# First FFN batch begun in the cross-attention's tail, clearing in pieces, first maxima in two bank pairs, roots inside the steps, a float16 shift tile

### Which function is being tuned?

```python
# x: 4 batches x 512 tokens x 128
x = x + L0_attn(layernorm(x))
x = x + L0_xattn(ctx_1024, layernorm(x), mask)      # 16 heads of 64; keys: 77 of ctx and 512 of x
x = x + L0_ffn(layernorm(x))
x = x + L1_attn(layernorm(x))                       # 16 heads of 8, causal, alibi
x = x + L1_xattn(layernorm(x), ctx_1024, ctx_1024)
x = x + L1_ffn(layernorm(x))                        # 32 experts, top 6

# L0_ffn
x_prev = concatenate([zeros((B, 1, C)), x[:, :-1, :]], axis=1)
xr = mu_r * x + (1.0 - mu_r) * x_prev
xk = mu_k * x + (1.0 - mu_k) * x_prev
r = sigmoid(einsum('btc,dc->btd', xr, W_r))
k_act = square(relu(einsum('btc,dc->btd', xk, W_k)))
out = r * einsum('btc,dc->btd', k_act, W_v)
```

### What does the change do?

It has these parts. (1) The normalised batch 0 is made inside the cross-attention's last steps, and its turning and its four FFN products stand around the last denominators; a table load for the sigmoid stands there too. (2) The last denominators take the 77-key chunk straight from the exponents with two more products, and no longer from GpSimd's last addition. (3) The alibi rows are made in the cross-attention's prologue; the clearing of a_kbd and a_v is cut into 12 and 8 pieces. (4) VectorE no longer repeats the statistics of batch 3, and squares batch 0 before its first roots. (5) The first nine maxima alternate between two pairs of banks. (6) The roots for batches 1 to 3 are taken two pieces a step in L1_attn's first seven steps. (7) In those 96 steps the weighing of values stands ahead of the maxima and the side product. (8) The cross-attention's shift tile is float16, and is turned by a product with a float16 identity. Six tiles move or share room.

```diff
-        hn0 = sb(top, "hn0", [P, NT, D])
-        wm = sb(top, "wm", [P, 4, P])
+        early = sb(top, "early", [P, 2, NT, D])
+        hn0, wm = early[:, 0], early[:, 1]
...
+        al = sb(top, "al", [P, AG, T])
+        hs0 = sb(top, "hs0", [P, T + 1])
...
-            NM = sb(ctx, "x1_nm", [P, 2, NT, P])
+            NM = sb(ctx, "x1_nm", [P, 2, NT, P], F16)
...
-            for j in range(4):
+            for j, bank in enumerate((W0, W0 + 1, SIDEB, PVB)):
                 items[("spread", PAIRS - 4 + j)] = len(order)
-                order.append((("spread", PAIRS - 4 + j), j))
...
                 nc.gpsimd.memset(NM[:], 0.0).then_inc(nm_zero, 1)
+                pool.wait_ge(normed, 1)
+                nc.gpsimd.iota(al[:, AG - 1, :], pattern=[[1, T]], base=0, channel_multiplier=0,
+                               allow_small_or_imprecise_dtypes=True).then_inc(al_made, 1)
+                pool.wait_ge(al_made, 1)
+                for g in range(AG):
+                    if g == AG - 1:
+                        pool.wait_ge(al_made, g + 1)
+                    nc.gpsimd.tensor_scalar(al[:, g, :], al[:, AG - 1, :], aslope[:, g:g + 1], None, ALU.mult
+                                            ).then_inc(al_made, 1)
                 for pair in range(PAIRS):
-                    for c in range(1, XCH):
+                    for c in range(1, XCH - (pair == PAIRS - 1)):
                         k = rows_of[c]
...
-                            nc.vector.memset(R[:, 0:1], 0.0).then_inc(next_scaled, 1)
+                            nc.vector.memset(hs0[:, 0:1], 0.0).then_inc(next_scaled, 1)
...
+                    if b == B - 1 and s in (34, 35, 36, 37):
+                        t = s - 34
+                        if t == 0:
+                            act.wait_ge(next_scaled, 1)
+                        ins = nc.scalar.activation(hn0[:, t, :], xall[:, t, :], ACT.Identity, bias=rs2[:, 0, t:t + 1],
+                                                   scale=rs[:, 2, t:t + 1])
+                        if t == NT - 1:
+                            ins.then_inc(next_by_act, 1)
...
-                act.wait_ge(next_scaled, 1)
-                for t in range(NT):
-                    nc.scalar.activation(hn0[:, t, :], xall[:, t, :], ACT.Identity, bias=rs2[:, 0, t:t + 1],
-                                         scale=rs[:, 2, t:t + 1])
+                act.wait_ge(next_turned, 1)
+                nc.scalar.copy(hs0[:, 1:T + 1], psum[:, S0, :]).then_inc(next_by_act, 1)
+                nc.scalar.activation(rs[:, 3, 0:1], gamma, ACT.Sigmoid)
...
                         pe.wait_ge(nm_ready, n + 1)
-                        ins = turn(bank_of(x), lambda t: NM[:, n % 2, t, :])
+                        for t in range(NT):
+                            ins = mm(o[:, t * P:(t + 1) * P], NM[:, n % 2, t, :], identh[:])
...
-                    pe.wait_ge(sum_done, 8 * (g + 1))
+                    final = g == GROUPS - 1
+                    pe.wait_ge(sum_done, 8 * (g + 1) - final)
                     if g % 2 == 0 and g >= 2:
                         pe.wait_ge(den_inv, 2 * g)
                     for e in range(2):
                         for i in range(2):
                             j = 2 * e + i
                             ins = mm(psum[32 * j:32 * j + 32, DENB, :], den_rows[:, g % 2, :],
-                                     acc[:, (2 * g + i) % 3, e, :], start=g % 2 == 0, stop=g % 2 == 1)
+                                     acc[:, (2 * g + i) % 3, e, :], start=g % 2 == 0,
+                                     stop=g % 2 == 1 and not (final and i == 1))
+                    if final:
+                        for e in range(2):
+                            j = 2 * e + 1
+                            ins = mm(psum[32 * j:32 * j + 32, DENB, :], den_rows[0:C, 1, :],
+                                     pr[0:C, XCH - 1, e, :], start=False)
                     ins.then_inc(den_made, 1)
 
...
                 weigh(STEPS - 1)
+                pe.wait_ge(next_by_act, 1)
+                pe.wait_ge(exp_done, 2 * STEPS)
+                turn(S0, lambda t: hn0[:, t, :]).then_inc(next_turned, 1)
                 denominators(GROUPS - 1)
+                pe.wait_ge(next_by_act, 2)
+                pe.wait_ge(next_scaled, 1)
+                for bank, w in ((S0, 2), (S0 + 1, 0)):
+                    mm(psum[:, bank, :], wm[:, w, :], hs0[:, 1:T + 1], stop=False)
+                    mm(psum[:, bank, :], wm[:, w + 1, :], hs0[:, 0:T], start=False)
                 pe.wait_ge(max_taken, XCH * PAIRS)
-                pe.wait_ge(exp_done, 2 * STEPS)
+                pe.wait_ge(o_kept, PAIRS)
                 for j in range(4):
                     make_side(("spread", PAIRS - 4 + j))
                 for j in range(4):
...
-                if s == 2 and g % AG == 0 and b + 1 < B:
+                if s == 2 and g % AG == 1 and b + 1 < B:
                     return ("h", b + 1)
...
+            def max_bank(i):
+                return S0 if i < AHEAD and i % 2 else W0
...
-                nc.gpsimd.iota(jr[:], pattern=[[1, T]], base=0, channel_multiplier=0,
-                               allow_small_or_imprecise_dtypes=True).then_inc(f_al, 1)
-                pool.wait_ge(f_al, 1)
-                nc.gpsimd.tensor_scalar(al[:, 0, :], jr[:], aslope[:, 0:1], None, ALU.mult).then_inc(f_al, 1)
-                nc.gpsimd.memset(kbd[:], 0.0).then_inc(a_kz, 1)
-                for g in range(1, AG):
-                    nc.gpsimd.tensor_scalar(al[:, g, :], jr[:], aslope[:, g:g + 1], None, ALU.mult).then_inc(f_al, 1)
-                nc.gpsimd.memset(va[:], 0.0).then_inc(f_al, 1)
-                pool.wait_ge(f_al, AG + 2)
+                for g in range(3):
+                    for j in range(4):
+                        nc.gpsimd.memset(kbd[:, g, j, :], 0.0).then_inc(a_kz, 1)
+                for i in range(2):
+                    for t in range(NT):
+                        nc.gpsimd.memset(va[:, i, t], 0.0).then_inc(f_al, 1)
+                pool.wait_ge(f_al, 2 * NT)
...
                 norm_half(2)
-                for t in range(NT * (B - 1), NT * B):
-                    ins = nc.vector.bn_stats(stats[:, t, :], xall[:, t, :])
-                link(ins)
+                square_k(0)
                 all_coefs(link, NT * (B - 1), NT * B)
                 norm_half(3)
-                square_k(0)
...
-                for i in range(NI):
+                for i in range(AHEAD):
                     take_max(i)
-                keep_side(("v", 0))
-                all_coefs(link, NT, NT * B)
-                nc.vector.memset(rs[:, 1, 0:1], 0.0).then_inc(a_scaled, 1)
-                for i in range(NI, AHEAD):
-                    take_max(i)
+                    if i == NI - 1:
+                        keep_side(("v", 0))
+                pieces = coefs(link, NT, NT * B)
 
                 for n in range(STEPS):
                     g, s = divmod(n, NI)
...
-                    if s == 4 and g < len(parts):
-                        low(g)
+                    if s == 4 and 2 <= g < 2 + len(parts):
+                        low(g - 2)
...
+                    if n < 7:
+                        next(pieces, None)
+                        next(pieces, None)
+                        if n == 6:
+                            nc.vector.memset(rs[:, 1, 0:1], 0.0).then_inc(a_scaled, 1)
...
-                keep_h(0)
+                positive_k(0)
                 norm_half(1)
+                gate_r(0)
+                keep_h(1)
                 norm_half(2)
                 norm_half(3)
-                positive_k(0)
-                gate_r(0)
-                keep_h(1)
                 positive_k(1)
                 gate_r(1)
...
-                    if s == 1 and g % AG == 0 and g // AG + 1 < B:
+                    if s == 1 and g % AG == 1 and g // AG + 1 < B:
                         normalise(g // AG + 1, range(NT))
...
+                    M0 = max_bank(i)
+                    if i == 1:
+                        pe.wait_ge(f_kk, B)
+                        pe.wait_ge(f_rk, B)
+                    if i >= AHEAD:
                         pe.wait_ge(a_mt, i)
+                    elif i >= 2:
+                        pe.wait_ge(a_mt, i - 1)
                     if m == 0:
                         pe.wait_ge(a_ql, g + 1)
...
-                turn_h(0)
-                receive(0)
                 turn_h(1)
                 value_f(0)
                 receive(1)
...
                         pe.wait_ge(a_kv, kept(("v", 0)))
-                        pe.wait_ge(f_rk, B)
+                        pe.wait_ge(a_mt, AHEAD - 1)
                         pe.wait_ge(f_added, B)
                     scores(n)
+                    if s <= 1 and g >= 1:
+                        values(g - 1, 2 + s)
+                    if s in (3, 5):
+                        values(g, (s - 3) // 2)
                     if n + AHEAD < STEPS:
                         max_item(n + AHEAD)
```

(70 more changed lines are left out.)

### What did one profiled run look like?

How to read it: one execution, slowest core, us unless ns; L and a number is a source line. 1 busy time by engine, 2 the same in 40 slices (tenths; PEclk the granted TensorE clock), 3 DMA queues, 4 the chain that set the end, 5 groups by cost and what they waited for, 6 DMA issues and landing times. The chain is left out here.

```text
span 1219.3 us, 17546 instructions
## 1 busy us (share of the span) xinstructions
PE 1059.4 (87%) x6162; PEld 427.0 (35%) x6162; DVE 790.9 (65%) x1602; ACT 622.8 (51%) x1085; POOL 532.3 (44%) x374
## 2 busy tenths in 40 slices
PE   3679999999999999999675889898768886699997
PEld 2223333232323233332232344343335454344443
DVE  6875574656465655583466777676459886856665
ACT  5345554555455545453233665656527654444553
POOL 5216655555665656575420212121227442145554
PEclk9699999999999999999787999999969899889999
DMA  4000000000000000000110000000000000000000
GB/s 155 1 1 1 1 1 1 1 1 1 1 1 1 1 1 1 1 1 1 73 42 5 12 11 9 10 10 9 6 1 1 1 1 1 0 1 10 10 1 18
DMA packets 10850, 12.35 MB, mean 10 GB/s; under 512 B 2005, under 2 KB 9739, under 8 KB 10507
## 3 DMA queue, kind: packets, MB, share of 16 engines
q1 hardware_dynamic: 10763, 11.22, 2.9%
HBM read 8.07 MB, written 1.05 MB: 7 GB/s over the span
## 5 line engine op out<-in xcount | busy, mean ns | idle before, releaser
L600 POOL TENSOR_TENSOR x_acc<-x_acc,x_p 128x1024 f32<-128x1024 f32 (+1 forms) x96 | 226.1, 2355 | 87.4 <-ACT x_p L827 86.2
L677 DVE TENSOR_REDUCE x_pm<-psum 128x2 f32<-128x1024 f32 x128 | 156.6, 1225 | 125.3 <-PE psum L69 125.0
L827 ACT ACTIVATE x_p<-psum 128x512 f32<-128x512 f32 x256 | 138.9, 595 | 159.9 <-PE psum L69 159.9
L69 PE MATMUL psum<-x_p,x_v 128*64 128x512 f32 (+1 forms) x640 | 173.8, 620 | 0.0
L1286 DVE TENSOR_REDUCE a_nm<-psum 128x2 f16<-128x768 f32 (+1 forms) x96 | 101.1, 1053 | 62.0 <-PE psum L69 61.4
L600 POOL TENSOR_TENSOR x_acc<-x_p 128x1024 f32<-128x1024 f32 x32 | 75.2, 2350 | 150.2 <-ACT x_p L827 150.2
L1178 POOL TENSOR_SCALAR_AFFINE_SELECT a_p<-a_p 128x512 f32<-128x512 f32 x64 | 40.9, 639 | 220.4 <-ACT a_p L1462 220.4
L2094 POOL TENSOR_TENSOR moe_hl<-moe_hm,moe_hh 128x512 f16<-128x512 f32 x68 | 79.1, 1163 | 118.6 <-ACT moe_hh L2220 118.6
L1462 ACT ACTIVATE a_p<-psum 128x1024 f32<-128x1024 f32 (+1 forms) x96 | 84.5, 880 | 90.0 <-PE psum L69 88.9
L1779 POOL TENSOR_TENSOR x_e<-x_e,x_ge 128x462 f32<-128x462 f32 (+1 forms) x48 | 50.4, 1057 | 56.8 <-ACT x_e L1909 53.7
L2130 DVE TENSOR_TENSOR moe_th<-psum,moe_sg 128x512 f32<-128x512 f32 x64 | 44.2, 690 | 47.3 <-PE psum L69 47.3
(11 more groups left out here) (383 smaller groups left out, 2220.3 us busy)
## 6 DMA issues: line engine op xcount, KB each, us to landing
ffn_gu<-in_gate_up SPq DMA_DIRECT2D x1, 2176.0 KB, 8.7
a_kbd<-a_kg SPq DMA_DIRECT2D x64, 32.0 KB, 1.8
ffn_dn<-in_down SPq DMA_DIRECT2D x1, 1088.0 KB, 11.1
xall<-in_x SPq DMA_DIRECT2D x4, 256.0 KB, 3.6
out<-xall SPq DMA_DIRECT2D x4, 256.0 KB, 2.3
wT<-in_square SPq DMA_DIRECT2D x1, 704.0 KB, 7.2
xw<-in_L_xattn_Wq SPq DMA_DIRECT2D x1, 512.0 KB, 6.6
xw<-in_L_xattn_Wk SPq DMA_DIRECT2D x1, 512.0 KB, 7.5
```

The source lines that it names most:

```text
L69: return nc.tensor.matmul(o, lhsT, rhs, start=start, stop=stop, skip_group_check=True)
L600: nc.gpsimd.tensor_tensor(dst, first, pr[0:k, c, :, :], ALU.add).then_inc(sum_done, 1)
L677: ins = nc.vector.tensor_reduce(pm[:, g, c, k::2, 0], psum[:, w:w + 2, :], AX.X, ALU.max)
L827: nc.scalar.activation(pr[0:k, c, e, :], psum[0:k, S0 + e, :], ACT.Exp, bias=mcol[0:C, b:b + 1] if c == NT else 0.0).then_inc(exp_done, 1)
```

### How long did it take before?

| what | us |
|---|---|
| median of three runs | 1223.11 |
| the profiled execution: its time, and its span | 1221.03, 1219.3 |
| mean granted TensorE clock | 0.951 |
| busy: PE, DVE, ACT, POOL | 1059.4, 790.9, 622.8, 532.3 |
| L0_xattn: last additions on POOL (three) | 577.66 to 584.98 |
| last denominators on PE, and their reciprocal on DVE | 585.03 to 586.97, 587.09 to 590.45 |
| last statistics of x in that block, and the first work of the next | 601.89, 602.71 |
| POOL: clearing of a_kbd (one memset, 128x6144) | 604.92 to 610.20 |
| FFN of batch 0: turning hn, copy ffn_h, products on PE | 602.73, 603.86, 604.50 to 610.40 |
| first maxima of L1_attn on PE, first scores of its step 0 | 643.67, 665.83 |

### What did the forecast say?

Between two stages no engine is full and TensorE's granted clock is below one, so the chain's latency sets the time. Gains 12 + 9 - 2 + 4 + 3 = 26 us give about 1197, rounded up to 1198 us, range 1189 to 1207.

### Faster or slower?

New time over old: 0.975, so faster.

The changed kernel takes 1192.40 us (median of four runs, 1190.78 to 1193.28) beside 1223.09 us for the kernel before (1221.59 to 1223.35, four runs): a ratio of 0.975, 95% interval 0.9736 to 0.9764. The profiled execution took 1193.28 us, with a span of 1191.2 us, where the kernel before had 1219.3: the span fell by 28.1 us.

A forecast was written before the change was run, and what follows sets the result against it.

The forecast's parts named there:

- The tail and the FFN's start: From the cross-attention's last denominators to L1_attn's first normalisation: it should come near 617.5, not 629.16, 12 us sooner.
- the denominators that no longer wait for GpSimd: In the cross-attention's tail: the last denominators, no longer waiting for GpSimd, end about 1 us sooner.
- What stood ahead of the square: FFN's start: batch 0's square came at 615.73 behind turning, copy, products, statistics, roots, table load; should come near 605.5.
- The clearing: FFN's start: VectorE's first root operation, 4.32 us, ended with GpSimd's one clearing; in pieces most of that goes.
- The first maxima: Start of L1_attn: with two pairs and no roots there, nine reductions take about 10.5 us, not 19: minus 9.
- The roots in the steps: L1_attn's first steps: the roots moved there return in seven busy steps and cost plus 2 us.
- values ahead of the maxima: L1_attn's steps: values placed first fill part of TensorE's 10.4 us of waits for the maxima: minus 4 us.
- The float16 shift: Cross-attention: turning takes about 0.5 us in each of 16 shifts, in float16 about half, on a full engine: minus 3.
- The way to the other side: L1_attn's 96 steps: side products last start exponents late, 0.35 us each, costing 34 us: about 1235 us; slower had 0.03.

### Why was the prediction right, and where it was not?

The kernel fell from 1223.09 to 1192.40 us, by 30.7 us. The main cause is that at two places engines no longer stood waiting for one another. The first is the stretch from the cross-attention's end to L1_attn's first normalisation, which fell from 27.27 to 15.52 us; the second is the stretch from L1_attn's first maxima to its first scores, which fell from 22.16 to 12.61. The prediction named both and said 1198 us. With one part put back at a time, the whole kernel took 9.1 us longer with one pair of PSUM banks for the first nine maxima, about 7.7 with the square of batch 0 behind the roots (from runs that lie wide, 1198.03 to 1205.51), 5.5 with one memset for each clearing, 3.2 with the FFN products of batch 0 back in their block, and 2.9 with a float32 shift tile. The roots are VectorE's chain of small operations that makes one over the square root of a variance.

- **The tail and the FFN's start, 12 us predicted.** The two measured 3.0 and 11.75 us, 14.8 together. The direction was right; the term was too small by 2.8 us, 2.0 of them in the cross-attention's tail. There the prediction counted 1 us for the denominators that no longer wait for GpSimd (1.4 by the traces). It left out the eight products that spread the reciprocals: before, TensorE had stood idle for 5.02 us ahead of them and ran them at a granted clock of 0.50; behind the early products they ran at 1.00, 1.6 us shorter.
- **What carries the FFN's start.** The prediction put the square of batch 0, the early products and the clearing in one sum. With the old order of square, roots and statistics put back alone, the stretch grew by 6.2 us; with the products put back alone, by 2.8; with undivided clearings alone, by 6.1. So the order is worth more than the products, and the clearing as much as the order in the changed kernel. The three come to 15.1 us, more than the 11.75 won, so they don't simply add up to the gain, and the clearing's share of it stays open.
- **What stood ahead of the square.** The prediction counted a table load among what the square of batch 0 came behind. In the trace of the kernel before it didn't: ScalarE's relu, which the square waits for, ran from 615.12 to 615.69 us, and the load came after it. The relu stood behind two normalisations of batch 3, and these behind VectorE's roots:

```profile
614.34 0.88 ACT L1354 ACTIVATE a_p<-xall,rs 128x128 f32<-128x128 f32 x2 [8.35 <-DVE a_p L1190]
615.12 0.57 ACT L1366 ACTIVATE a_p<-psum 128x512 f32<-128x512 f32 x1
615.71 1.28 ACT L1372 ACT_TABLE_LOAD   x1
```

- **The clearing: cut in pieces, most of the 4.32 us of the first root operation should go.** That operation took 0.51 us, so the hold is gone. But with undivided clearings the changed kernel took 1197.90 us, 5.5 over 1192.40: the alibi rows had moved away from in front of them, and four normalisations were held, for 8 us in all. The pieces are worth more after the change than the row of before could tell.
- **The first maxima, 9 us predicted.** They gave 9.55. With one pair of banks again the same stretch took 19.37 us, so 6.8 are the second pair, what the granted clock did with it included (0.72 with one pair, 0.86 with two). That kernel took 1201.46 us, 9.1 over 1192.40: of the parts undone alone, the second pair is the one that cost most.
- **The roots in the steps, 2 us of cost; values ahead of the maxima, 4 us of gain.** The 96 steps of L1_attn gained nothing: first to last exponent took 216.5 us before and 216.6 after. The step of the prediction that failed is that weighing the values ahead of the maxima would fill 4 us of TensorE's wait for them. With the values last again the exponents took 216.8 us; the kernel took 1194.10 us (1192.05 to 1195.95), which overlaps with the changed kernel. The waits for the maxima were 9.7 us with the values last and 7.9 with them first, those for the exponents 11.4 and 18.4: what one wait lost the other gained, and more. The cost of 2 us for the roots wasn't tried by itself. It can be there unseen: the kernel before began its steps at a granted clock of 0.50, the changed one at 1.00. With one pair of banks the steps began at 0.50 too, with the roots in them, and took 218.3 us, 1.8 more than before the change; other parts differ as well.
- **The float16 shift, 3 us.** By the prediction's own terms (0.5 us halved, in each of 16 shifts) it would have been 4. With the float32 tile put back, the time was 1195.26 us, and the cross-attention from its first to its last shift took 3.1 us more, exactly what it had taken before the change.
- **The way to the other side.** Were side products last to delay each exponent by 0.35 us, the prediction had said, the kernel would take 1235 us. The waits for the exponents did grow by 7.0 us against the order with values last, but the steps took no longer for it.

So the sum of 26 us came near the 28.1 us of span in part by luck, because errors met: 2.8 us too little in the tail and at the FFN's start, 0.6 too little at the maxima, 2.1 us too much in the steps, and 0.8 us net of small leads and losses that weren't forecast. The rest of the 30.7 us lies in which executions were profiled: that of the kernel before took 1221.03 us, 2.1 under its median, and that of the changed kernel 1193.28, 0.9 over its own.

### What carries over to other kernels?

Between two stages where engines wait for one another, look at what an engine does in program order ahead of the one result that the next engine waits for: a square moved in front of a chain of roots on VectorE, its relu in front of normalisations on ScalarE, and repeated statistics left out were together worth 6.2 us, more than four products made a stage early (2.8 us). When a wait falls in a table of waits, look at the time from mark to mark as well: one of 9.7 us shrank to 7.9, another grew from 11.4 to 18.4, and the steps took as long. Moving work off an engine also moves what stands behind it on that engine: an undivided clearing that held one root operation before the change held four normalisations when it was put back after it.

### What was not expected of the hardware?

- A float32 TENSOR_SCALAR of VectorE stood still while GpSimd's memset ran, in float16 (5.22 us) as in float32 (3.66 us): with undivided clearings, 128x128 normalisations took 4.71 and, three together, 8.11 us. VectorE's BATCH_NORM_STATS2 and its products of two operands weren't held: in the kernel before, four of the former took 0.86 us while the memset began at 604.92, and in the changed kernel, with pieces of a_v's memset running from 602.80, SCALAR_TENSOR_TENSOR took 0.16 us. The Trainium skill, "SBUF — State Buffer", section "Who interferes with whom", says that `tensor_scalar` can enter a mode that needs the port pair shared with GpSimd, and that the one which comes second waits for the whole instruction of the first. For the memsets the trace agrees, with the end of the hold at the memset's end. Beside GpSimd's three TENSOR_SCALARs (610.19 to 614.85 us in the kernel before, some 1.6 us each) it does not: two root operations of VectorE, TENSOR_SCALARs too, took 0.63 and 0.17 us.
- In pieces of 128x512 the hold became 0.45 to 0.51 us for each of three root operations, float32 and int32, so a clearing in pieces isn't free. It took 6.05 us in place of 5.22 for a_kbd.
- The first copy of a turned shift came at 77.2 us in the changed kernel and at 76.2 before, with a granted clock from 60 to 64 us of 0.76 in place of 1.00. That is not the change's doing: in the seven kernels of the experiments, all with the new prologue, it came at 75.5 to 77.9 us, and the clock there was 0.76 to 1.00.
